# Sixty-seven added products on TensorE in a fused window-attention, causal-attention and expert kernel

**Profile.** One profiled execution on the slowest core, in us unless ns is written; L12 is line 12 of the kernel. 1 busy time (PEld: TensorE's weight loads), 2 busy tenths in 40 slices (PEclk: granted clock), 3 DMA queues, 4 the chain that ended last, 5 costly groups with the idle time before them and its releaser, 6 DMA issues. The chain is left out here.

```text
span 260.3 us, 8249 instructions; the slowest of 8 cores (256.1 to 260.3 us)
## 1 busy us (share of the span) xinstructions
PE 207.8 (80%) x3576; PEld 163.2 (63%) x3576; DVE 157.5 (61%) x338; ACT 114.6 (44%) x204; POOL 21.9 (8%) x29
## 2 busy tenths in 40 slices
PE   0269994587858686967949798989988999999994
PEld 0248883475656576845628575556767687788883
DVE  2196679558437255753986913404323688988886
ACT  1247857868225223728220368655696203300000
POOL 6000000205200000000533300000000000000000
PEclk9999998555757859999995799999999999999999
DMA  5999700000000000000000000000000000000022
GB/s 122 266 200 353 218 3 0 5 3 3 5 5 3 5 3 3 3 1 3 0 3 3 0 3 3 5 4 3 3 3 3 0 0 4 0 0 0 3 81 81
DMA packets 6898, 9.09 MB, mean 35 GB/s; under 512 B 1556, under 2 KB 5584, under 8 KB 6608
## 3 DMA queue, kind: packets, MB, share of 16 engines
q1 hardware_dynamic: 6272, 8.23, 11.2%
q10 hardware_dynamic: 432, 0.33, 0.4%
q0 software_dynamic: 160, 0.02, 0.1%
HBM read 7.53 MB, written 1.05 MB: 33 GB/s over the span
## 5 line engine op out<-in xcount | busy, mean ns | idle before, releaser
L918 PE MATMUL ps<-w_h,s_h 128*128 128x512 f32 (+1 forms) x144 | 54.3, 377 | 3.4 <-DVE s_l L751 2.4
L918 PE MATMUL ps<-w_l,s_h 128*128 128x512 f32 (+1 forms) x144 | 52.5, 365 | 0.0
L918 PE MATMUL ps<-w_h,s_l 128*128 128x512 f32 (+1 forms) x144 | 52.5, 364 | 0.0
L842 DVE TENSOR_REDUCE lm<-ps 128x4 bf16<-128x1024 f32 (+1 forms) x24 | 27.7, 1216 | 15.2 <-PE ps L1150 15.2
L918 PEld LDWEIGHTS ps<-w_h,s_h 128*128 128x128 f32 x144 | 30.3, 210 | 9.3 <-DVE s_l L751 3.0
L664 DVE SCALAR_TENSOR_TENSOR res<-ps,gates,res 128x256 f32<-128x256 f32 x64 | 30.7, 483 | 4.2 <-PE ps L918 1.1
L918 PEld LDWEIGHTS ps<-w_h,s_l 128*128 128x128 f32 x144 | 30.3, 211 | 3.5
L918 PEld LDWEIGHTS ps<-w_l,s_h 128*128 128x128 f32 x144 | 30.3, 211 | 3.2
L421 POOL TENSOR_TENSOR w_l<-w_raw,w_h 128x512 fp32r<-128x512 f32 (+1 forms) x14 | 16.9, 1215 | 125.2 <-PE ps L1150 66.8
L580 ACT ACTIVATE probs<-ps 128x768 f32<-128x768 f32 x32 | 23.6, 814 | 5.5 <-PE ps L1185 5.4
L646 DVE TENSOR_TENSOR s_l<-ps,s_h 128x512 fp32r<-128x512 f32 x16 | 10.7, 687 | 15.5 <-ACT s_h L452 15.4
(11 more groups left out here) (180 smaller groups left out, 357.1 us busy)
## 6 DMA issues: line engine op xcount, KB each, us to landing
w_raw<-in_w_all SPq DMA_DIRECT2D x2, 1024.0 KB, 14.6
w_raw<-in_w_all SPq DMA_DIRECT2D x2, 512.0 KB, 9.7
res<-in_x_nat SPq DMA_DIRECT2D x2, 512.0 KB, 11.6
out<-res SPq DMA_DIRECT2D x8, 128.0 KB, 1.9
w_raw<-in_w_all SPq DMA_DIRECT2D x2, 256.0 KB, 8.2
w_raw<-in_w_all SPq DMA_DIRECT2D x4, 128.0 KB, 7.3
fo<-in_x_chan SPq DMA_DIRECT2D x1, 512.0 KB, 9.2
fo<-in_x_chan ACTq DMA_DIRECT2D x2, 128.0 KB, 3.8
```

The lines of the kernel that those rows point to most:

```text
L842: v.tensor_reduce(dst, src, AX.X, ALU.max).then_inc(free_of(phase, i, s), 1)
L918: o = pe.matmul(dst, lhs[a](k), rhs[b](k), start=n == 0, stop=n == len(terms) - 1)
```

**Starting point.**

- time, median of 3 runs: 263.16 us (262.62 to 263.29)
- the profiled execution's own time: 262.09 us
- its span, slowest core: 260.3 us
- TensorE busy: 207.8 us (80%), x3576
- VectorE busy: 157.5 us (61%)
- ScalarE busy: 114.6 us (44%)
- mean granted TensorE clock, by core: 0.891 to 0.908

**Computes.**

```python
x = x + conv(_gn(x))        # group norm; 8x8 shifted windows, 16 heads of 16; x is (32, 16, 16, 256)
    q, k, v = (xw @ Wq.T), (xw @ Wk.T), (xw @ Wv.T + bv)
    logits = einsum(q/|q|, k/|k|) * scale + 16*sigmoid(bias)   # masked between regions
    o = softmax(logits) @ v;  z = o @ Wo.T + bo
t = x.reshape(32, 256, 256)
t = t + attn(_ln_t(t))      # 16 heads, causal over the 256 tokens of an image
    q, k, v = split(x @ w_qkv);  softmax(mask(q k / 4)) @ v @ w_out
t = t + ffn(_ln_t(t))       # 8 experts 256x256, gates softmax, the two best summed
```

**Change tried.** The table of the hook is filled: 19 phases behind the first projection now issue 1 to 12 products each, 67 in all. Each is the 128x128 bf16 identity times the identity repeated to 512 columns, written to the phase's own bank before the phase's own waits. Nothing reads them. No other line changes.

```diff
-FILL = {}
+FILL = {("G4q", 1): 2, ("M0", 0): 3, ("Mr0", 0): 10, ("Ws0", 0): 5, ("Ws1", 0): 4, ("Wv1", 0): 5, ("Wt2", 0): 1, ("Wt1", 1): 2, ("Ws3", 1): 1, ("L1t0", 1): 12, ("L1t1", 1): 3, ("LM1b", 0): 1, ("LM1r", 0): 5, ("LM2a", 0): 1, ("LM2b", 0): 2, ("LM1a", 1): 6, ("V10", 0): 1, ("V20", 1): 1, ("E1c", 0): 2}
```

**Estimate beforehand.** TensorE was taken to set the pace from 46 us on, in places at 1.2 GHz. 263 us less 11 won back plus 5 of exposed additions gave 257 us, range 251 to 263.5 for 8 in 10.

**Outcome.** Run time went down by 1.3%.

The kernel with the 67 added products takes 259.52 us (median, 259.31 to 259.97), against 262.89 us for the kernel before in the same comparison. The ratio is 0.9869, 95% interval 0.9834 to 0.9903: 3.4 us faster. The profiled execution took 259.43 us, its slowest core (core 5) 257.6 us.

The account below looks back on a forecast made before the run.

Parts of the forecast that it names:

- The clock fell for lack of work on TensorE: Before 46 us: the clock fell after TensorE was busy only 2.83 of 7.00 us, and stayed down.
- the 2.83 of 7.00 us: TensorE's busy time in 39 to 46 us, after which the forecast said the clock fell.
- About 11 us won back: From 46 us on: expected gain from a higher clock, out of 18.4 us at most if it held everywhere.
- The causal stretch was mended: Fourth listed low-clock stretch, 8.50 us long at granted clock 0.61: should be mended, at most 2.9 us gained.
- the middle: Between the first and fourth low-clock stretches: mended only in part, with at most 5.7 and 3.0 us to gain.
- Small products gained less than half: Products of 64 columns would gain less than half from full clock, one reason not to expect all 18.4 us.
- The additions weigh 16 us: All 67 added products of 512 columns, 0.24 us each from start to start at full clock: 16 us of TensorE.
- Two thirds of them hidden: Two thirds of the additions fall into TensorE's 28 us idle between 39 and 145 us; about 5 us exposed.
- The first stretch would be mended: 46 to 65 us, granted clock 0.50: should be mended, gaining at most 6.8 us.

**Why the prediction was right in direction and too large in size.**

The forecast was 257 us, 251 to 263.5, "faster" the likeliest. Measured: 259.52 us against 262.89 us. The time lies in the range; the fall was 3.4 us and not 6.

**The main cause of the gain** is the granted clock. Products of no use, laid into TensorE's waits, hold it at 2.4 GHz or bring it back there sooner where it had fallen to 1.2 GHz, and TensorE's own work gets shorter. Clearest in the causal layer: with the 30 additions of its phases alone the stretch from the last window transposes to the first causal scores fell from 44.0 to 41.6 us on the mean of the cores, its time at half clock from 7.3 us to none, and the kernel took 260.97 against 262.58 us (ratio 0.9909, 0.9863 to 0.9955). With the 29 additions of the window phases alone the kernel took 262.42 us (ratio 0.9978, 0.9937 to 1.0018), no clear gain.

**The clock fell for lack of work on TensorE: held for the fall near 44 us.** Right before it, in 39 to 44 us on core 0, TensorE was busy 2.61 of 5.00 us; the 2.83 of 7.00 us that the forecast names reach past it. With the additions six of the eight cores still fell there, but were back at full clock by 48.9 us, where without them it took until 66.1 to 68.6 us. The eight transposes of q that stood behind the fall take 1.04 us instead of 1.94, and with the ten additions ahead of the first transposed maxima taken out they take 1.94 us again on a core looked at. The Trainium skill, "TensorE: Matmul & The Clock Gate", section "What's actually happening", says that the clock is gated by how busy the array was recently; this trace agrees: core 1, where the additions made TensorE busy 4.90 of 7.00 us in 39 to 46, did not fall.

**About 11 us won back: less.** Only 20 of the 51 us at half clock went away (51.3 to 31.0 us, mean of the cores). TensorE's own products, between the first transposes and the last product, were busy 181.7 us before and 175.0 us after, 6.7 us less; the fall is 10.0 us if the time in which an addition overlaps an own product is put to the addition alone. The causal stretch was mended as forecast (7.3 to 1.7 us at half clock), the middle hardly (23.4 to 20.2). Small products gained less than half, as forecast: 64 window scores took 1.30 us at half clock and 0.91 us at full.

**The additions weigh 16 us: somewhat more.** Counted from start to start, as the forecast counted, they weigh 18.4 us on the mean core; as busy time, 20.0 us. Part of them runs at the half clock they are there to lift: the ten ahead of the first transposed maxima took 4.02 us on core 5, where the clock had fallen, and 2.33 us on core 1, where it had not. The same page of the Trainium skill, section "Wait — 56ns, not 53.3ns?", gives 426.7 ns from start to start for 512 columns cold and 215.7 ns warm; the trace agrees (twelve in 2.76 us at full clock, five in 2.32 us at half, each with one product's own length in it).

**Two thirds of them hidden: held.** TensorE's idle time shrank by 12.7 us, 69% of the 18.4 (64% of the 20.0). That leaves 5.7 us exposed where the forecast had 5, and 8.4 us won back where it had 11: 8.4 - 5.7 = 2.7 us on the mean core, where 11 - 5 = 6 was forecast. In the forecast's own measure the term that was mis-sized is thus mainly the gain. Counted by busy time it would be the price (10.0 won, 7.3 exposed). The two counts differ by as much as the miss, and the runs do not choose between them; the 2.7 us holds in both.

**The first stretch would be mended: the clock was, the time was not.** From the first transposes of q and k to the bias product the time at half clock fell from 20.6 to 7.8 us, but the length only from 26.0 to 25.5. With the overlap put to the additions, TensorE's own work shrank by 4.6 us, 9.2 us of additions came in, and 5.0 us of them went into idle time. Taking the ten out made the stretch 27.6 us. Taking fourteen others out, ahead of two groups of window scores and the first products with v, made it 24.5 us. So in this stretch the ten pay and the fourteen do not pay for themselves. The times have the same order but do not prove it, as the intervals overlap: ratio 0.9947 without the ten (0.9891 to 1.0002), 0.9869 with all 67 (0.9834 to 0.9903), 0.9840 without the fourteen (0.9790 to 0.9891).

**What was not foreseen: a price at the end.** Behind the first causal scores the clock was full before. There the last four additions cost 0.6 us (105.8 against 105.2 us), and three cores fell to half clock for 3.4 us at about 152 to 156 us and lost 1.3 us more (107.1 us). That dip showed on three cores with the causal additions alone and on none with the window additions alone. What brings it on is not shown, and a lack of work is not seen ahead of it: on core 5 TensorE was busy 6.39 of 7.00 us in 145 to 152.

**Still open** is the middle, from the bias product to the last window transposes. It gained 2.0 us with only four additions in it and nearly as much half clock as before (23.4 to 20.2 us), but between cores of one execution it lies anywhere from 36.1 to 42.1 us, and over all 64 cores looked at it grows with its time at half clock (correlation 0.78). In every kernel with additions ahead of it its mean was below the 41.7 us before (39.1 to 40.4 us), and 41.1 us with none of them. Which addition shifts it, and how much of the 2.0 us is chance, one profile of each kernel cannot tell. What the profile does show is why the additions reach so little of it: of its 9.7 us of idle time before, 9.6 were waits for which the profile names no engine, and the long ones stand inside a phase, where the hook, ahead of a phase's first product, cannot put anything. Three of them on core 0 before are as long as the longest waits for VectorE and ScalarE or nearly so:

```profile
72.51 0.43 PE L1058 MATMUL ps<-neg,pick 16*64 16x64 bf16 x29 [1.68 <-issue]
76.61 0.41 PE L1068 MATMUL ps<-fq,fk 16*64 16x64 f32 x7 [2.00 <-issue]
88.11 0.30 PE L1068 MATMUL ps<-fq,fk 16*64 16x64 f32 x6 [2.36 <-issue]
```

After the change 7.8 us of such waits were left there, and the clock fell on every core at 69.3 to 72.8 us.

**What to carry to other kernels.**

A product of no use is paid for unless TensorE would have waited there, and it is paid nearly double while the clock is low (five took 2.32 us at half clock, 1.25 us at full). Put such products into waits that come just before the clock falls or right after, and look stretch by stretch at three numbers together (own busy time, added busy time, idle time): the granted clock alone rose from 0.60 to 0.85, mean of the cores, from the first transposes of q and k to the bias product, and that stretch gained half a microsecond. Leave them out where the clock is full and TensorE is nearly always busy.

**What the runs showed of the hardware that was not expected.**

The place of a fall differs between cores of one execution that run the same program: with all 67 additions core 1 had no low clock in the first stretch and took 24.4 us, core 5 had 9.4 us of it and took 26.0 us.

```profile
38.11:62.51 24.40, 18.61 (x624) 12.34 (x622) 18.49 (x32) 18.89 (x25) 4.76 (x5) 1.00 0.01 3
```

```profile
37.21:63.23 26.02, 21.76 (x624) 13.36 (x622) 18.57 (x32) 19.27 (x25) 4.54 (x5) 0.82 0.01 3
```

The other surprise is how little a full clock is worth there: the two cores differ by 1.6 us, and the additions alone by more than that (7.27 us busy on core 1, 10.02 us on core 5).

A stretch behind additions can also come out worse. With the 29 of the window phases alone the causal stretch, which holds none of them, took 45.0 instead of 44.0 us, with 10.4 instead of 7.3 us at half clock. Between the cores of that execution the half clock ran from 3.4 to 13.7 us, so one profile does not show that the additions caused it.
